# Two chunks and two chunks: another order for the experts' two products

## What was changed

The list `FFN` gives each of the 64 positions its chunk. Before, the four hidden chunks of expert e+1 were followed by the four output chunks of expert e. After, two hidden chunks, two output chunks, two hidden chunks, two output chunks follow one another. The first expert's hidden chunks (positions 0 to 3) and the last expert's output chunks (60 to 63) stay where they were. All engines derive their own order from this list: the relu and the casts of a pair follow its second hidden chunk, the spread gate precedes the first output chunk of an expert, the gating follows its last. The tables of the attentions and the last layer are not touched.

```diff
 FFN = [(HIDDEN, 0, c) for c in range(HC)]
 for _e in range(E):
-    FFN += [(HIDDEN, _e + 1, c) for c in range(HC)] if _e + 1 < E else []
-    FFN += [(OUT, _e, c) for c in range(HC)]
+    for _c in (0, 2):
+        FFN += [(HIDDEN, _e + 1, c) for c in (_c, _c + 1)] if _e + 1 < E else []
+        FFN += [(OUT, _e, c) for c in (_c, _c + 1)]
 POSITIONS = len(FFN)
```

## The program it belongs to

```python
x = x + _L0_xattn_ref(_layernorm(x), ctx, ctx, ...)
...
# the experts, on x_flat of the normalised x
probs = jax.nn.sigmoid(x_flat @ Wg + bg)
weights = probs * (probs > THRESHOLD)
h = jax.nn.relu(jnp.einsum('td,edh->eth', x_flat, W1) + b1[:, None, :])
expert_out = jnp.einsum('eth,ehd->etd', h, W2) + b2[:, None, :]
combined = jnp.einsum('te,etd->td', weights, expert_out)
...
x = x + _L1_xattn_ref(_layernorm(x), ctx, ctx, ...)
x = x + _L1_ffn_ref(_layernorm(x), ...)
```

## Baseline

| what | value |
|---|---|
| median of 3 runs (lowest to highest) | 547.68 us (544.77 to 550.06) |
| span of the profiled execution | 549.8 us |
| TensorE products busy | 430.2 us (78%) |
| VectorE busy | 355.1 us (65%) |
| GpSimd busy | 259.6 us (47%) |
| ScalarE busy | 202.3 us (37%) |
| mean granted TensorE clock | 0.865 |

### Profiler output for the unedited kernel

How to read it: one execution, slowest core, us unless ns; L and a number is a source line. 1 busy time by engine, 2 the same in 40 slices (tenths; PEclk the granted TensorE clock), 3 DMA queues, 4 the chain that set the end, 5 groups by cost and what they waited for, 6 DMA issues and landing times.

```text
span 549.8 us, 9150 instructions
## 1 busy us (share of the span) xinstructions
PE 430.2 (78%) x3066; PEld 374.3 (68%) x3066; DVE 355.1 (65%) x656; ACT 202.3 (37%) x493; POOL 259.6 (47%) x248
## 2 busy tenths in 40 slices
PE   4645678797987898789887988798879977985574
PEld 3432577787876887678777977696769766873432
DVE  2642645767677488766876886788675875673343
ACT  0122425333734164335443543364333525241020
POOL 0433466565547254644556553755373448453000
PEclk9756679989999599978998998999896999798565
DMA  8556230014004000050005000500050001000100
GB/s 283 122 183 170 90 68 8 3 27 71 10 12 86 11 6 25 15 82 7 21 5 95 5 19 5 95 5 19 5 95 2 8 12 30 4 17 2 31 10 10
DMA packets 25451, 24.36 MB, mean 44 GB/s; under 512 B 10896, under 2 KB 23632, under 8 KB 24912
## 3 DMA queue, kind: packets, MB, share of 16 engines
q1 hardware_dynamic: 25424, 24.02, 19.5%
HBM read 9.33 MB, written 2.10 MB: 21 GB/s over the span
## 4 chain that ended last, share of the span: by engine, by line
PE 46%; DVE 21%; issue 12%; DMA 10%; ACT 5%; POOL 5%; SPq 1%; POOLq 0%; DVEq 0%; ACTq 0%
DMA att_q_stack<-att_q_split 6%; DVE reluH L924 5%; PE hidden L514 4%; PE expert_out L526 4%; PE att_scores L446 4%; PE hidden L516 3%; PE hidden L515 3%; PE expert_out L528 3%; PE expert_out L527 3%; PE att_misc L446 3%; ACT relu L709 2%; DMA att_exp<-w_dram 2%; PE att_misc L423 2%; PE att_misc L415 2%; POOL ln_rstd L1050 2%
## 5 line engine op out<-in xcount | busy, mean ns | idle before, releaser
L1066 POOL TENSOR_TENSOR reluL<-relu,reluH 128x512 fp32r<-128x512 f32 x128 | 165.2, 1292 | 121.0 <-DVE reluH L924 121.0
L709 ACT ACTIVATE relu<-hidden,columns 128x256 f32<-128x256 f32 x256 | 106.6, 471 | 143.9 <-PE hidden L516 143.1
L924 DVE CAST reluH<-relu 128x512 fp32r<-128x512 f32 x128 | 92.6, 724 | 31.1 <-ACT relu L709 30.5
L526 PE MATMUL expert_out<-reluH,w2H 128*128 128x256 f32 x256 | 83.3, 325 | 16.4 <-DVE rows L936 16.4
L514 PE MATMUL hidden<-ffn_xnH,w1H 128*128 128x256 f32 (+1 forms) x256 | 90.5, 353 | 0.0
L515 PE MATMUL hidden<-ffn_xnL,w1H 128*128 128x256 f32 (+1 forms) x256 | 75.3, 294 | 0.0
L516 PE MATMUL hidden<-ffn_xnH,w1L 128*128 128x256 f32 (+1 forms) x256 | 75.2, 294 | 0.0
L528 PE MATMUL expert_out<-reluH,w2L 128*128 128x256 f32 x256 | 75.1, 293 | 0.0
L527 PE MATMUL expert_out<-reluL,w2H 128*128 128x256 f32 x256 | 75.0, 293 | 0.0
L1073 POOL TENSOR_TENSOR experts_sum<-experts_sum,rows 128x256 f32<-128x256 f32 x48 | 35.8, 746 | 61.4 <-DVE rows L936 61.3
L526 PEld LDWEIGHTS expert_out<-reluH,w2H 128*128 128x128 f32 x256 | 52.0, 203 | 18.8 <-issue 10.3
(11 more groups left out here) (128 smaller groups left out, 767.0 us busy)
## 6 DMA issues: line engine op xcount, KB each, us to landing
att_q_stack<-att_q_split SPq DMA_DIRECT2D x48, 128.0 KB, 4.2
att_q_stack<-mask_rows SPq DMA_DIRECT2D x9, 512.0 KB, 5.3
att_exp<-w_dram SPq DMA_DIRECT2D x4, 1024.0 KB, 6.3
att_k_stack<-k_parts SPq DMA_DIRECT2D x96, 16.0 KB
att_k_stack<-relu SPq DMA_DIRECT2D x2, 512.0 KB, 6.8
outT_dram<-x SPq DMA_DIRECT2D x8, 128.0 KB, 1.9
x<-xT_dram SPq DMA_DIRECT2D x1, 896.0 KB, 4.6
rows<-ctxT_dram SPq DMA_DIRECT2D x2, 256.0 KB, 4.1
```

The costliest lines, as they stand in the source:

```text
L526: nc.tensor.matmul(y_ps, w2H[:, e, cols], rH[e % 2][:, c, :], start=c == 0, stop=False)
L709: f = nc.scalar.activation(r[e % 2][:, c + i, :], hp[c // 2][:, T * i:T * (i + 1)], ACT.Relu, bias=b1[:, k + i:k + i + 1])
L924: nc.vector.tensor_copy(rH[e % 2][:, c:c + 2, :], r[e % 2][:, c:c + 2, :]).then_inc(s_rH, 1)
L1066: nc.gpsimd.tensor_tensor(rL[e % 2][:, c:c + 2, :], r[e % 2][:, c:c + 2, :], rH[e % 2][:, c:c + 2, :].bitcast(F32), ALU.subtract).then_inc ...
```

## Timing with the edit

Change in run time: +6.1%.

The kernel after takes 582.3 us (median of 4, 579.64 to 584.55) against 548.87 us for the kernel before; the ratio is 1.0607, 95% interval 1.0542 to 1.0672. Ratios in this document leave disturbed executions out of both sides, so they differ, by up to 0.02, from quotients of the medians. The time lies outside the predicted range of 526 to 557 us, and the direction was wrong.

The account below looks back on a forecast made before the run. Bound: the chain of waits through the first attention in each turn of about 58 us. Gains 1.15 + 0.9 + 1.2 against losses 1.0 + 0.5 + 0.5 + 0.3, about 1 us net, some 7 us over seven turns: 547.7 becomes 541, range 526 to 557.

Parts of the forecast that it names:

- gains of 3.25 us a turn: Per turn: 1.15 and 0.9 us ahead of the first attention's query, 1.2 us ahead of the softmax division.
- Gate bank: Spread gate directly behind the last layer's steps in their bank: TensorE waits about 1 us at mix_r, 0.5 at the variance.
- 1.15 + 0.9 us a turn gained ahead of the first attention's query: VectorE: late cast leaves the place ahead of att_q, 1.15 us; query's split no longer meets GpSimd, perhaps 0.9 us.
- 1.2 us a turn gained ahead of the softmax division: VectorE: late cast moves behind the division att_recip, freeing up to 1.45 us, entered in the sum as 1.2.
- The cast ahead of mix_xn: VectorE: relu's cast now lands ahead of mix_xn, adding about 0.5 us before mix_r, which already waited 0.61 us.
- The gap between two experts' sums: Gap shrinks from four hidden chunks to two, costing perhaps 0.3 us a turn.
- The other side: Gate bank's waits and shorter gap stop TensorE, half-rate stretch spreads: 2 us a turn lost, 561 us; slower over 1%: 0.23.

## Afterwards

### Why the prediction was wrong

The main cause: one spread gate, the sixth of a turn, came two positions earlier and so directly behind the last layer's final product (mix_v) in the bank that they share. TensorE, which works in order, stood there 2.36 us a turn in six turns (14.2 us in all) until VectorE had read the bank, and the products behind it ran at half the clock for a time. With that one gate put back and everything else of the change kept, the kernel took 560.2 us instead of 582.3 (548.87 for the kernel before). With the gates alone moved early and the old order of chunks kept, it took 572.1. In the sum of the prediction this place is missing, and of its gains of 3.25 us a turn only 0.15 us came.

- **Gate bank, the step that failed first.** The prediction saw that the spread gate would come directly behind the last layer's steps, but summed only two of the three places: about 1 us behind the product mix_r and 0.5 us behind the variance. In the turn compared product by product they measured 1.24 and 0.85 us. The third place, the product mix_v at position 45 with the gate now at 46, was left out of the sum. It measured 3.9 us of delay (2.36 of them TensorE idle, the rest mainly the gate and six expert products at half the clock) and 1.7 us more for the values behind it at half rate, more than everything else together.
- **1.15 + 0.9 us a turn gained ahead of the first attention's query: nothing came.** The relu's cast that stood ahead of the query on VectorE did leave its place, and VectorE's part of the query's split did shrink from 1.33 to 0.42 us. But the query, att_q, had another release: its own product on TensorE, which VectorE then waited 0.79 us for, so that att_q started only 0.19 us sooner: counted from VectorE's last addition of the preceding turn, after 7.73 us in the kernel before and after 7.54 us in the changed one. The new order also put a relu ahead of ScalarE's half of the split, and the transfer of the split query began later. It landed 14.9 to 15.0 us after the same addition in both kernels, and also where ScalarE's half was put ahead of that relu and the transfer's first part was issued 0.47 us sooner. What holds it there was not tried.
- **1.2 us a turn gained ahead of the softmax division: it had slack.** The prediction took the division for a part of the chain of waits that bounds the turn. The reciprocal followed its product at once, as forecast, but from that product to the output projection TensorE took 4.52 us against 4.67: 0.15 us came out. In the kernel before, the chain that ended last goes there from the product that feeds the division (L474) to the projection (L485) through products of TensorE alone, without the cast and the division:

```profile
260.38 1.00 PE att_misc L474 x16
261.38 0.86 PE att_scores L479 x16
...
265.12 0.57 PE att_misc L485 x2
```

- **The cast ahead of mix_xn, put at 0.5 us, cost little.** TensorE's wait ahead of mix_r was 0.61 us before and 0.66 after; in the turn compared, mix_r lost 0.21 us beyond the delay of the gate ahead of it.
- **The gap between two experts' sums, put at 0.3 us a turn.** With all gates put back it showed as a wait of 1.00 us in four turns and 0.76 in two, because the gating of the fourth expert stood behind the whole of VectorE's mix_in. With half of mix_in moved behind the gating as well, turns at a full clock fell from 54.57 and 54.98 to 54.06 and 54.03 us.
- **The other side was rightly described and undersized.** The prediction's strongest way to a slower kernel, waits that "stop TensorE in its own queue" and a half-rate stretch that spreads, is what happened. It was priced at 2 us a turn over seven turns; the six turns with a last layer beside the experts lost 4.05 on average.
- **Clock.** The mean granted clock of the timed runs was 0.843 to 0.858 after, and in the kernel before, measured in two later comparisons, 0.854 to 0.891. One turn that has no last layer, and so no wait for the gate bank, grew from 50.45 us at a clock of 0.98 to 54.58 at 0.90. Its wait for the query's transfer was nearly the same (1.99 us before, 2.05 after), but behind it the clock was at 0.50 for some 9 us after and stayed at 1.00 before. So part of the loss is clock and no wait of the gate bank; what makes the difference there is not shown.

The order of chunks need not lose: with the gates put back, half of mix_in behind the gating and ScalarE's copy of the query ahead of a relu, it ran 539.8 us against 551.6 for the kernel before. That the order itself gains is not shown. The two other moves were not tried in the old order, and at nearly the same clock a turn took 55.63 us at 0.97, against 55.67 at 0.96 in the kernel before.

### What to carry to other kernels

When one list sets the order of several engines, write down for each shared bank who leaves it and who enters next, at every place and not only at those that come to mind: one gate moved by two positions cost 22 us. A shorter operation gains only where it is the last release of what follows; look at what released the next instruction before counting its time. Price a new wait on TensorE with the products behind it at half rate: they may run so, as at all six places here.

### What was not expected of the hardware

- Behind a single wait of 2.36 us the clock stood at 0.50 for the next 4 us, and 32 products took 3.57 instead of 1.87 us. At all six such places of the changed kernel it fell to half; with the old order of chunks and the gates early, behind a wait of the same 2.36 us, it stayed at 1.00.
- Runs of the same kernel on one core differed by 2.5% with the clock: 539.79 us at 0.891 and 553.49 us at 0.864.
- VectorE's total fell by 31 us (9%) while the kernel got 6% slower.
